# First loads over two queues, queries' and keys' weights turned first, value products behind the first maxima

### What is the reference?

```python
# x (2,1024,256), ctx (2,77,256), 16 heads of 16, 8 experts, top 2, hidden 1024, all float32
q = split_heads(layernorm(x) @ Wq.T + bq)
k = split_heads(ctx @ Wk.T + bk)
v = split_heads(ctx @ Wv.T + bv)
scores = (q @ k.T * tau[b] + delta[b, key]) / 4
x = x + (softmax(scores) @ v) @ Wo.T + bo        # heads joined before Wo
t = layernorm(x)
gates = softmax(t @ gate_w); top 2 of 8, their weights normed to a sum of 1
x = x + sum over the two of weight * (gelu(t @ fc_w[e]) @ proj_w[e])
```

### What does the change do?

The five loads of weights and context are spread over two issuing engines: SyncE issues x, Wq, Wv and the biases, ScalarE the two forms of delta, Wk, context and Wo, each weight with a semaphore of its own. TensorE turns Wq, Wk, context and Wv, in this order, each as it lands; keys are projected ahead of the first rows' transposes. The value products stand behind the first four maxes, and so does the turning of Wo, in the place of what the filler there did before; the four filler matmuls now stand before the first rows' transposes. VectorE splits delta before the first layer norm, whose scratch moves from SBUF to PSUM. The two stores of padding rows come after delta's moves. Finally the split of the output bias into bfloat16 parts, which stood at step 5 of block 0 on VectorE, stands at step 15.

```diff
-BIAS_AT = 5
+BIAS_AT = 15
...
-        ln = sb("ln", [P, 5, T])
+        ln_first = ps[:, SUMB, 512 - 5 * T:512].rearrange("p (i t) -> p i t", i=5)
...
         def _(sp):
-            for i, w in enumerate((Wk, Wv, Wq, Wo)):
-                sp.dma_start(w_nat[:, i], ...).then_inc(w_loaded, 16)
-            sp.dma_start(ctx_nat, ...).then_inc(ctx_loaded, 16)
-            sp.dma_start(d_row, ...).then_inc(f_loaded, 16)
-            sp.dma_start(d_col[:, 0, :], ...).then_inc(f_loaded, 16)
+            sp.dma_start(w_nat[:, 2], Wq...).then_inc(w_loaded[2], 16)
+            sp.dma_start(w_nat[:, 1], Wv...).then_inc(w_loaded[1], 16)
...
-            sp.dma_start(out[N:N + LIST_PAD, :]..., pad_rows...)
-            sp.dma_start(lists[DUMMY:DUMMY + LIST_TILE, :]..., pad_rows[:])
             sp.wait_ge(d_split, 1)
             (six dma_start of dparts)
+            sp.dma_start(out[N:N + LIST_PAD, :]..., pad_rows...)
+            sp.dma_start(lists[DUMMY:DUMMY + LIST_TILE, :]..., pad_rows[:])
...
         def _(pe):
             pe.wait_ge(consts_ready, 1)
-            pe.wait_ge(w_loaded, 64)
-            for w in range(4):
-                (4 transposes of w into bank w)
+            turn_weights(2, 2)
+            turn_weights(0, 0)
             pe.wait_ge(ctx_loaded, 16)
             (4 transposes of the context)
+            turn_weights(1, 1)
...
-            pe.wait_ge(setup_act, 4)
-            first_rows(0, 1)
-            pe.wait_ge(setup_act, 5)
+            pe.wait_ge(setup_act, 3)
             (8 matmuls: keys)
-            (8 matmuls: values, banks 4 and 7)
             pe.wait_ge(consts_ready, 2)
+            stay_busy(0, FILL["first_max"])
+            first_rows(0, 1)
...
             project_queries(0, 0, 1, MAXB[1])
             project_queries(0, 1, 1, SIDE[1])
             pe.wait_ge(d_moved, 96)
-            pe.wait_ge(setup_dve, B)
             for t in range(T):
                 maxes(0, 0, t, (MAXB, KEYS)[t % 2])
-            stay_busy(SUMB, FILL["first_max"])
+            project_values()
+            turn_weights(3, SUMB)
             turn_maxes(0, 0)
-            stay_busy(SUMB, FILL["first_turn"])
+            stay_busy(KEYS[0], FILL["first_turn"])
             maxes(0, 1, 0)
             pe.wait_ge(gate_loaded, 16)
+            pe.wait_ge(setup_act, 7)
             body(0, post=False)
...
         def _(act):
-            (copies of Wk, Wv, Wq, Wo, context; copy_rows(1, 0); keys with bias)
+            act.dma_start of d_row, d_col, Wk, ctx, Wo
+            copy_weights(1, wqT[:], 2)
+            copy_weights(2, wkvT[:, 0], 0)
+            (context)
+            copy_weights(4, wkvT[:, 1], 1)
+            (keys with bias)
+            copy_rows(1, 0)
...
+            copy_weights(9, woT[:], SUMB)
             copy_maxes(0, 0)
...
         def _(dve):
-            dve.wait_ge(x_loaded, 16); statistics1(); first_rstd(); first_scale(xn_ready)
             (delta: d_col, three bfloat16 parts)
+            dve.wait_ge(x_loaded, 16); statistics1(); first_rstd(); first_scale(xn_ready)
...
-            for b in range(B): (v + bv)
             dve.wait_ge(consts_ready, 2)
             for t in range(T):
                 largest(0, 0, t, (MAXB, KEYS)[t % 2], first_top)
+            dve.wait_ge(setup_pe, 8)
+            for b in range(B): (v + bv)
             largest(0, 1, 0)
```

More of the change, by code:

```diff
@@ L258, in build @@
         pad_rows = x1[:, :, :].rearrange("p t d -> p (t d)")[:, 0:SUB * ROW].rearrange("p (h r) -> p h r", h=SUB)
-        ctx_loaded, w_loaded, b_loaded, f_loaded = sem("ctx_loaded"), sem("w_loaded"), sem("b_loaded"), sem("f_loaded")
+        ctx_loaded, w_loaded, b_loaded, f_loaded = sem("ctx_loaded"), [sem(f"w_loaded{i}") for i in range(4)], sem("b_loaded"), sem("f_loaded")
         x_loaded, gate_loaded = sem("x_loaded"), sem("gate_loaded")
@@ L368, in _ @@
             sp.dma_start(x_in[:], x_rows[0:BLK, :].rearrange("(t p) d -> p t d", p=P)).then_inc(x_loaded, 16)
-            for i, w in enumerate((Wk, Wv, Wq, Wo)):
[L370 to L373, removed]
+            sp.dma_start(w_nat[:, 2], Wq.rearrange("(m p) d -> p m d", p=P)).then_inc(w_loaded[2], 16)
+            sp.dma_start(w_nat[:, 1], Wv.rearrange("(m p) d -> p m d", p=P)).then_inc(w_loaded[1], 16)
             sp.dma_start(bk_sb[:], bk.rearrange("(m p) -> p m", p=P), allow_slow_non_contiguous=True).then_inc(b_loaded, 16)
@@ L381, in _ @@
             sp.dma_start(gate[:, :, 0:E], gate_w.rearrange("(k p) e -> p k e", p=P)).then_inc(gate_loaded, 16)
-            sp.dma_start(out[N:N + LIST_PAD, :].rearrange("(h p) d -> p h d", p=P), pad_rows[:, :, 0:D]).then_inc(out_stored, 16)
-            sp.dma_start(lists[DUMMY:DUMMY + LIST_TILE, :].rearrange("(h p) r -> p h r", p=P), pad_rows[:]).then_inc(pads_written, 16)
             sp.wait_ge(d_split, 1)
@@ L388, in _ @@
                                  d_bf3[:, i * B * KV:(i + 1) * B * KV]).then_inc(d_moved, 16)
+            sp.dma_start(out[N:N + LIST_PAD, :].rearrange("(h p) d -> p h d", p=P), pad_rows[:, :, 0:D]).then_inc(out_stored, 16)
+            sp.dma_start(lists[DUMMY:DUMMY + LIST_TILE, :].rearrange("(h p) r -> p h r", p=P), pad_rows[:]).then_inc(pads_written, 16)
             def load_block(dst, k, loaded):
@@ L556, in _ @@
             for m in range(KD):
-                pool.wait_ge(setup_act, 6 + m)
+                pool.wait_ge(setup_act, 5 + m)
                 batch_keys(0, m)
@@ L624, in _, with turn_weights @@
             pe.wait_ge(consts_ready, 1)
-            pe.wait_ge(w_loaded, 64)
-            for w in range(4):
+            def turn_weights(w, bank):
+                pe.wait_ge(w_loaded[w], 16)
                 for k in range(KD):
                     for m in range(KD):
-                        last = pe.transpose(ps[:, w, k * D + m * P:k * D + (m + 1) * P], w_nat[:, w, m, k * P:(k + 1) * P], ident[:])
+                        last = pe.transpose(ps[:, bank, k * D + m * P:k * D + (m + 1) * P], w_nat[:, w, m, k * P:(k + 1) * P], ident[:])
                 last.then_inc(setup_pe, 1)
+            turn_weights(2, 2)
+            turn_weights(0, 0)
             pe.wait_ge(ctx_loaded, 16)
@@ L664, in _, with project_values @@
                 last.then_inc(setup_pe, 1)
[L665 to L668, removed]
             pe.wait_ge(consts_ready, 2)
+            stay_busy(0, FILL["first_max"])
+            first_rows(0, 1)
+            def project_values():
+                pe.wait_ge(setup_act, 6)
+                for b in range(B):
+                    for k in range(KD):
+                        last = pe.matmul(ps[0:KV, OUTB, b * D:(b + 1) * D], ctxT[:, k, b * KV:(b + 1) * KV], wkvT[:, 1, k, :], start=(k == 0), stop=(k == KD - 1))
+                    last.then_inc(setup_pe, 1)
             def project_queries(k, m, n, bank):
@@ L834, in list_rows @@
                 last.then_inc(lx_made, 1)
-            pe.wait_ge(setup_act, 6)
+            pe.wait_ge(setup_act, 5)
             project_queries(0, 0, 1, MAXB[1])
             project_queries(0, 1, 1, SIDE[1])
+            pe.wait_ge(consts_ready, 2)
             pe.wait_ge(d_moved, 96)
-            pe.wait_ge(setup_dve, B)
             for t in range(T):
                 maxes(0, 0, t, (MAXB, KEYS)[t % 2])
-            stay_busy(SUMB, FILL["first_max"])
+            project_values()
+            turn_weights(3, SUMB)
             turn_maxes(0, 0)
-            stay_busy(SUMB, FILL["first_turn"])
+            stay_busy(KEYS[0], FILL["first_turn"])
             maxes(0, 1, 0)
             pe.wait_ge(gate_loaded, 16)
+            pe.wait_ge(setup_act, 7)
             body(0, post=False)
@@ L993, in _, with copy_weights @@
         def _(act):
[L995 to L998, removed]
+            act.dma_start(d_row, fside.rearrange("(a b) k -> a (b k)", a=1)).then_inc(f_loaded, 16)
+            act.dma_start(d_col[:, 0, :], fside.rearrange("b k -> k b"), allow_slow_non_contiguous=True).then_inc(f_loaded, 16)
+            act.dma_start(w_nat[:, 0], Wk.rearrange("(m p) d -> p m d", p=P)).then_inc(w_loaded[0], 16)
+            act.dma_start(ctx_nat, ctx_in.rearrange("b k d -> k b d")).then_inc(ctx_loaded, 16)
+            act.dma_start(w_nat[:, 3], Wo.rearrange("(m p) d -> p m d", p=P)).then_inc(w_loaded[3], 16)
+            def copy_weights(n, dst, bank):
+                act.wait_ge(setup_pe, n)
+                act.copy(dst, ps[:, bank, :].rearrange("p (k d) -> p k d", k=KD)).then_inc(setup_act, 1)
+            copy_weights(1, wqT[:], 2)
+            copy_weights(2, wkvT[:, 0], 0)
+            act.wait_ge(setup_pe, 3)
             act.copy(ctxT, ps[:, 4, 0:KD * B * KV].rearrange("p (k n) -> p k n", k=KD)).then_inc(setup_act, 1)
+            copy_weights(4, wkvT[:, 1], 1)
             def copy_rows(n, second):
@@ L1003, in copy_rows @@
                     act.copy(xnT[:, second, c, :], ps[:, SIDE[c], :]).then_inc(xT_copied, 1)
-            copy_rows(1, 0)
             act.wait_ge(b_loaded, 80)
             for m in range(KD):
```

(15 more changed lines are left out.)

### Where does the old version spend its time?

One profiled execution on the slowest core, in us unless ns is written; L12 is line 12 of the kernel. 1 busy time (PEld: TensorE's weight loads), 2 busy tenths in 40 slices (PEclk: granted clock), 3 DMA queues, 4 the chain that ended last, 5 costly groups with the idle time before them and its releaser, 6 DMA issues.

```text
span 421.5 us, 9701 instructions
## 1 busy us (share of the span) xinstructions
PE 380.4 (90%) x3163; PEld 267.5 (63%) x3164; DVE 270.8 (64%) x754; ACT 188.8 (45%) x316; POOL 179.4 (43%) x182
## 2 busy tenths in 40 slices
PE   0988899989998898987999999999999999999980
PEld 1733234333533433746887988989888988998870
DVE  5358976897777688997797455545454555564440
ACT  1538689699769758617422222222222222221210
POOL 7207448347774873745375122222222222232221
PEclk9999999999999999999999999999999999999996
DMA  6222544446456545332387223323333333332221
GB/s 196 93 98 78 191 133 151 161 140 198 140 157 206 177 148 177 127 108 93 52 260 132 41 49 49 39 37 50 50 50 50 51 50 52 54 47 44 28 26 12
DMA packets 37695, 42.11 MB, mean 100 GB/s; under 512 B 4276, under 2 KB 32540, under 8 KB 37660
## 3 DMA queue, kind: packets, MB, share of 16 engines
q1 hardware_dynamic: 30508, 32.30, 25.7%
q0 software_dynamic: 7152, 9.34, 13.8%
HBM read 27.55 MB, written 14.08 MB: 99 GB/s over the span
## 4 chain that ended last, share of the span: by engine, by line
PE 59%; DVE 25%; DMA 4%; ACT 4%; issue 4%; POOL 1%; SPq 0%; DVEq 0%; POOLq 0%; ACTq 0%
PE ps L876 21%; PE ps L892 17%; PE ps L731 4%; PE ps L694 3%; DVE attnT L1200 3%; PE ps L905 3%; DVE ps L1186 3%; PE ps L742 2%; PE ps L712 2%; DMA out<-x_in,y_row 2%; PE ps L678 2%; DVE rows L1173 2%; DMA arena<-in_L_xcond_Wo 2%; DVE arena L1488 1%; PE ps L643 1%
## 5 line engine op out<-in xcount | busy, mean ns | idle before, releaser
L1100 ACT ACTIVATE arena<-ps 128x512 f32<-128x512 f32 x78 | 46.5, 597 | 154.7 <-PE ps L876 152.6
L876 PE MATMUL ps<-arena,fcw 128*128 128x256 f16 (+1 forms) x1056 | 112.2, 256 | 3.3 <-DVE arena L1279 1.6
L876 PEld LDWEIGHTS ps<-arena,fcw 128*128 x1056 | 91.0, 98 | 15.2 <-issue 5.0
L892 PE MATMUL ps<-prw,arena 128*128 x768 | 94.3, 273 | 0.2 <-DVE arena L1488 0.2
L1486 DVE CAST arena<-arena 128x512 f16<-128x512 f32 x78 | 33.9, 435 | 84.3 <-ACT arena L1100 83.9
L892 PEld LDWEIGHTS ps<-prw,arena 128*128 128x128 f16 x768 | 74.9, 98 | 9.2 <-issue 0.7
L607 POOL DMA_INDIRECT out<-x_in,y_row x20 | 31.7, 1586 | 68.7 <-DVE x_in L1493 56.8
L607 POOL DMA_INDIRECT out<-attnT,y_row x19 | 29.5, 1552 | 72.1 <-DVE attnT L1493 63.0
L1488 DVE TENSOR_TENSOR arena<-arena 128x512 f16<-128x512 f32 x78 | 54.1, 693 | 2.7
L539 POOL TENSOR_TENSOR fcw<-w_stage,fcw 128x512 f16<-128x512 f32 x32 | 36.6, 1161 | 43.7 <-ACT w_stage L1037 43.5
L539 POOL TENSOR_TENSOR prw<-w_stage,prw 128x512 f16<-128x512 f32 x32 | 36.5, 1159 | 25.2 <-ACT w_stage L1037 22.7
(11 more groups left out here) (228 smaller groups left out, 452.4 us busy)
## 6 DMA issues: line engine op xcount, KB each, us to landing
w_stage<-in_L_ffn_fc_w SPq DMA_DIRECT2D x32, 256.0 KB, 2.9
w_stage<-in_L_ffn_proj_w SPq DMA_DIRECT2D x32, 256.0 KB, 3.0
lists<-x SPq DMA_DIRECT2D x9, 258.0 KB, 4.2
xnT<-lists SPq DMA_DIRECT2D x8, 258.0 KB, 2.7
qT<-lists SPq DMA_DIRECT2D x8, 258.0 KB, 2.7
x_in<-in_x SPq DMA_DIRECT2D x4, 512.0 KB, 4.1
x<-in_x SPq DMA_DIRECT2D x4, 512.0 KB, 4.5
out<-x SPq DMA_DIRECT2D x4, 512.0 KB, 4.2
```

Source lines behind the costliest of these rows:

```text
L876: last = pe.matmul(o, fcw[:, bass.ds(w + ((2 * k + wp) * F + f * P), P)], list_parts(t, s)[:, xp, k * rows:(k + 1) * rows], start=(n == 0) ...
L892: last = pe.matmul(ps[:, YB[s], h * D:(h + 1) * D], h16[:, step, hp, f2 * LIST_TILE + h * P:f2 * LIST_TILE + (h + 1) * P], prw[:, bass.ds( ...
L1100: act.activation(h32[:, step % 2, :], ps[:, HID[step % 2], :], ACT.Gelu, scale=1.0 / W_SCALE).then_inc(gelu_ready, 1)
```

### What were the times without the change?

| | before |
|---|---|
| median of 3 runs, us | 423.43 (423.01 to 424.69) |
| profiled execution's own time, us | 423.28 |
| its span, us | 421.5 |
| TensorE busy, us (share) | 380.4 (90%) |
| VectorE busy | 270.8 (64%) |
| ScalarE busy | 188.8 (45%) |
| GpSimd busy | 179.4 (43%) |
| granted TensorE clock, mean | 0.991 |
| chain that ended last: PE / DVE / DMA / ACT | 59% / 25% / 4% / 4% |
| 0 to 9.5 us: TensorE busy | 0.00 |
| 9.5 to 24 us: TensorE busy | 14.02 |
| 24 to 48 us: TensorE, VectorE, ScalarE busy | 19.87, 18.10, 16.08 |

### What was predicted before the run?

It saw the setup as one chain behind Wo's landing at 9.5 us, then three engines handing over work with little slack; 2.7 + 1.5 - 3.0 = 1.2 faster, a little more if waits absorb bias: 421.9 us, between 419.0 and 424.3.

### What happened to the run time?

The edit cost 1.9% of the run time.

| | before | after |
|---|---|---|
| median, us | 424.06 (423.01 to 425.20, 4 runs) | 432.36 (430.91 to 434.05, 4 runs) |
| profiled execution's own time, us | 423.28 | 430.91 |
| its span, us | 421.5 | 429.2 |
| TensorE busy, us | 380.4 | 385.6 |
| granted TensorE clock, mean | 0.991 | 0.977 |

The changed kernel is slower: 1.0193 of the time before, 95% interval 1.0167 to 1.0218, some 8.2 us; whether by more than 2% is left open by the interval. All of it is lost in one place. These are the lines of the page after that show it: the span, and in 40 slices TensorE's busy tenths and its granted clock in tenths of full speed.

The account below looks back on a forecast made before the run.

Parts of the forecast that it names:

- the sum: Whole kernel: 2.7 + 1.5 - 3.0 = 1.2 faster, a little more if later waits absorb part of the bias.
- 2.7 for the setup: Start of kernel: two queues put the queries at 14, 3.9 earlier; 1.2 is given back behind the first maxes.
- 1.5 for the split taken away from step 5: Block 0, step 5: TensorE waited only 1.46 for the bias split, so taking it away gains 1.5.
- 3.0 for the split at step 15: Before the next rows' scaling and reduction, 0.99 of slack: 3.0 of the split's 4.0 exposed; this move alone costs 1.5.
- the terms I named for it: Behind first maxes: value products 1.9 plus Wo's transposes 0.9 take 2.8, replacing four fillers and 0.4 of waiting; 1.2 given back.
- GpSimd idles there, so I take about 4.0 for the split, not 6.7: VectorE at step 15: bias split expected to take about 4.0 us beside an idle GpSimd, 3.0 of it exposed.
- My strongest case for the other side: Bias split at step 15 as slow as before (6.7, 5.7 exposed) against only 2.7 + 1.5: 424.9 us; slower by over 0.5% 0.11.

### Why was the prediction wrong?

I forecast 421.9 us, 1.5 below the 423.43 known then (the sum gave 1.2 and I added a little), and gave slower by over 0.5% 11 in 100. The kernel took 432.36, 1.9% more than before. The main cause is the move of the bias split on VectorE from step 5 to step 15 of block 0. Done alone in the kernel before, it made it 7.5 us slower (429.74 against 422.28); with it alone undone in the changed kernel, 1.2 of the 8.2 us were left (423.50). It acts in two parts: TensorE waits 5.49 us for a reduction that stands behind the split, and its granted clock then falls from 1.00 to 0.50, so that the next 8 us of matmuls cost 3.5 more. With 24 filler matmuls in that gap, whose result nobody reads, the clock stayed at 1.00 and the time fell to 1.0103 of before, from 1.0193.

The sum was 2.7 for the setup, plus 1.5 for the split taken away from step 5, minus 3.0 for the split at step 15. Between the traces these three terms measured 0.6, 1.6 and 9.2. The last is the step that failed: it had the length of the split wrong, and it left out the clock.

- **The setup's gain (2.7 predicted): mis-sized.** I let TensorE turn Wq and Wk from 5.5 us, finish the keys near 10, wait for GpSimd's constants until 10.9 and start the queries at 14. Wq landed at 6.59, Wk at 7.96 and the context at 9.27, the keys' products took 2.28 us and ended at 13.0, so that the constants held nothing, the fillers took 1.59 instead of about 1.0, and the queries started at 16.12. VectorE's layer norm, expected at 11.5, was ready at 14.2, just as TensorE came to it; with delta's row split as soon as it landed, it was ready at 10.45 and the queries started no more than 0.13 us earlier, so this miss cost almost nothing. The value products and Wo's turning behind the first maxima took back 1.05 us (from the first maxes to the first scores 7.93 instead of 6.88), where I had said 1.2; the terms I named for it give 1.4 even without the copy of Wo, so that part of the sum was loose and came out near by luck. The other error is the base. I measured against one trace in which Wo, the last weight, had landed at 9.50; in another trace of the same setup it landed at 7.91 and the first scores started at 26.33 instead of 28.26. Against that the new setup is late, and with the split back at its old place the change cost 1.2 us rather than giving any.
- **What the split cost at step 5 (1.5 predicted): right.** I read a wait of 1.46 us; the lead over the kernel before grew from 0.6 us at the first scores to 2.2 at the second maxima, so 1.6.
- **"GpSimd idles there, so I take about 4.0 for the split, not 6.7": the step that failed first.** The 4.0 was a fair size for the split alone (3.5 when GpSimd was made to wait until the split was done), but GpSimd does not idle there to the end. In the kernel before it is idle from 58.33 to 62.30, and then works at four weight parts for 4.51 us. The reciprocal roots of the next rows' layer norm stand ahead of the split and hold VectorE from 58.06 to 60.43, so the split has 1.8 us of that idle stretch and runs into the weight parts. It took 6.8, and 5.7 of that were exposed (the reduction behind it moved from 63.11 to 66.54 while all before it had come 2.2 earlier). My strongest case for the other side, the split as slow at step 15 as before, had just this 5.7.
- **What the sum left out: the clock.** It priced idle time of TensorE as idle time. Here 5.49 us of idling cost 9.0. With the 5.7 of the other case and 3.5 for the clock, less the 1.6 and 0.6 that the traces gave, the sum is 7.0, which is what stands between the two traces from the first product with Wo on. The 424.9 us of that case fell short by the clock and by the setup's gain.

One VectorE instruction of 0.42 us takes 1.32 when it stands beside GpSimd's, about the length of one of GpSimd's (1.15). The Trainium skill states a mechanism for this in "SBUF — State Buffer", section "Who interferes with whom": the two engines share one pair of ports, which one instruction holds to its end while the other engine's waits; VectorE's copies and casts can take that pair, and its operations with two inputs in SBUF contend with a GpSimd instruction that reads SBUF. The traces agree: beside GpSimd's parts the copy went from 0.23 to 1.06, the cast from 0.29 to 1.13. That GpSimd's work makes the split long is shown by holding it back; that it acts through the ports was not tried apart. The fall of the clock in an idle stretch is described by the Trainium skill in "TensorE: Matmul & The Clock Gate", Part 1: the array's default is the lower clock, and activity releases it. The traces agree with both levels, 1.00 and 0.50 of 2.4 GHz.

### What carries over to other kernels?

When a block of work moves to another step of an in-order engine, place it exactly: list what stands ahead of it on that engine at that step, add its length, and look at what the neighbour that shares its ports does in the whole stretch that it will really cover. When such a move makes TensorE wait for some microseconds in a stretch that it worked through at full clock, price the gap and the slower matmuls behind it (here 3.5 us on top of 5.5, and 3.1 on top of 2.1 when GpSimd was held back); fillers in the gap buy back only the second part. And take the gain of an earlier start from more than one trace, when the start hangs on the landing of loads: here it differed by 1.6 us between two.

### What did the runs show of the hardware?

When GpSimd was made to wait until the bias split was done, TensorE's gap shrank from 5.49 us to 2.14, from 61.4 to 63.6, and the clock fell all the same: it went to 0.50 at about 64.1, shortly after TensorE had started again, and was back at 70.9, nearly 7 us later. Nine of ten executions of that kernel had it, by their mean clock (0.979 to 0.983), and one did not (0.993), and took 423.26 against the median of 426.63 us. The same kernel thus has two times some 3.4 us apart. What decides between them was not tried, and neither were fillers in this shorter gap. In the changed kernel with the split back at step 5 the trace has no such gap at that place, and still four of ten executions had a lower mean clock (0.981 to 0.985) and took some 3 us more; in what stretch is open.
